# Attention and expert block: fp16 high/low tokens from the prologue on, fetched by transposing transfers

### What does this kernel compute?

```python
xn = (x - mean(x)) / sqrt(var(x) + 1e-5)
q = xn @ Wq.T
kv = xn @ Wkv_down.T                      # rank 64
k, v = kv @ Wk_up.T, kv @ Wv_up.T
attn = softmax(q @ k.T * 32 ** -0.5)      # per head, within a sequence of 256
a = (attn @ v) @ Wo.T
e = mod(floor(xn @ wr + br), 8)           # one expert for each token
f = relu(xn @ W1[e] + b1[e]) @ W2[e] + b2[e]
out = x + a + f
```

### What does the change do?

The normalised token goes to a passing float32 buffer (`xn_of`), and ScalarE rounds it to its fp16 high part, GpSimd (10 blocks) or VectorE (6 blocks, `LO_DVE`) subtracts for the low part, all before the transpose. The pairs lie in `xn16`. TensorE transposes eight 128x128 fp16 pieces for a block, and ScalarE (odd blocks) or VectorE (even blocks) copies them out of PSUM as they are. The scatter writes the pairs to `xsort`, now fp16 of twice the width; a group of four tiles comes back by one transposing transfer into `fT`, with three groups of room instead of two. The expert stage has no transpose and no token split of its own, three hidden buffers (`h32`) instead of two, and GpSimd's loop runs 12 tiles a turn instead of four. The row of maxima of unit u+1 is sent between the q and k parts of unit u+3. Two waits at the start of the expert stage change.

```diff
+    LO_DVE = (0, 3, 6, 9, 12, 15)
...
-    xsort = nc.dram_tensor("xsort", (NT * P, D), F32).ap()
+    xsort = nc.dram_tensor("xsort", (NT * P, 2 * D), F16).ap()
...
-        xn_all = sb("xn_all", [P, NC, D], F32)
-        xTh = sb("xTh", [D, NTOK], F16)
-        xTl = sb("xTl", [D, NTOK], F16)
+        xn16 = sb("xn16", [P, NC, 2, D], F16)
+        xT = sb("xT", [D, NC, 2, P], F16)
...
+        fT = xTf[:, 0:3072].rearrange("p (a s n) -> p a s n", a=3, s=2)
+        h32 = xTf[:, 5120:8192].bitcast(F32).rearrange("p (a n) -> p a n", a=3)
...
+        def xn_of(s):
+            if s < NSB - 4:
+                return xn32[:, NC - 16 + 4 * (s % 4):NC - 12 + 4 * (s % 4), :]
+            return vt[:, 1, 2 * (s % 2):2 * (s % 2) + 2, :].rearrange("p a (b d) -> p (a b) d", d=D)
+
+        def wait_home(engine, s):
+            if 4 <= s < NSB - 4:
+                wait_low(engine, s - 4)
+            if s >= NSB - 2:
+                wait_low(engine, s - 2)
+
+        def low_of(op, s, done):
+            hi, lo = (xn16[:, 4 * s:4 * s + 4, i, :] for i in range(2))
+            op(lo, xn_of(s), hi, ALU.subtract).then_inc(done, 1)
...
 # SyncE
                 part(32, 1, 3)
+                if between is not None:
+                    between()
                 if not k_first:
                     k_parts()
...
-                        load_stack(u + 3, k + 3)
-                    if not (last and k == 3):
+                        load_stack(u + 3, k + 3, between=lambda: load_max(u + 1, k + 1))
+                    elif not (last and k == 3):
                         load_max(u + 1, k + 1)
...
             def load_group(g):
-                sp.dma_start(xs[:, 4 * (g % 2):4 * (g % 2) + 4, :],
-                             xsort[4 * P * g:4 * P * (g + 1), :].rearrange("(c p) d -> p c d", p=P)
-                             ).then_inc(sp_ld[g % 2], 16)
+                if g >= 3:
+                    sp.wait_ge(pe_h, 4 * (g - 3) + 4)
+                sp.dma_start_transpose(fT[:, g % 3, :, :], xsort[4 * P * g:4 * P * (g + 1), :]).then_inc(sp_ld[g % 3], 16)
...
 # GpSimd
+            def low(s):
+                if s not in LO_DVE:
+                    pool.wait_ge(act_hi, s + 1)
+                    low_of(nc.gpsimd.tensor_tensor, s, pool_lo)
...
-                    in_=xn_all[:, j, :], in_offset=None).then_inc(pool_scat[g % 2], 16)
+                    in_=wf[:, j * 2 * D:(j + 1) * 2 * D], in_offset=None).then_inc(pool_scat[g % 2], 16)
...
 # ScalarE
-                nc.scalar.activation(xTh[:, s * SB:(s + 1) * SB], bank[2 + s % 3], ACT.Copy).then_inc(act_xTh, 1)
+                nc.scalar.activation(xTf[:, s * 2 * SB:(s + 1) * 2 * SB], bank[2 + s % 3].bitcast(F16), ACT.Copy
+                                     ).then_inc(act_xT, 1)
+
+            def high(s):
+                act.wait_ge(act_xn, s + 1)
+                act.wait_ge(pool_xn, s + 1)
+                if s >= NSB - 4:
+                    wait_low(act, s - 4)
+                nc.scalar.activation(xn16[:, 4 * s:4 * s + 4, 0, :], xn_of(s), ACT.Copy).then_inc(act_hi, 1)
...
 # VectorE
-            def low_T(s):
-                dve.wait_ge(act_xTh, s + 1)
-                cols = slice(s * SB, (s + 1) * SB)
-                V.tensor_tensor(xTl[:, cols], bank[2 + s % 3], xTh[:, cols], ALU.subtract).then_inc(dve_xTl, 1)
+            def low_xn(s):
+                if s in LO_DVE:
+                    dve.wait_ge(act_hi, s + 1)
+                    low_of(V.tensor_tensor, s, dve_lo)
+
+            def evac(s):
+                dve.wait_ge(pe_xT, s + 1)
+                V.tensor_copy(xTf[:, s * 2 * SB:(s + 1) * 2 * SB], bank[2 + s % 3].bitcast(F16)).then_inc(dve_xT, 1)
...
-                if t + 2 < NTC:
-                    tok_high(t + 2)
                 hid_high(t)
-                if t + 2 < NTC:
-                    tok_low(t + 2)
...
 # TensorE
-                for i in range(4):
-                    ins = nc.tensor.transpose(bank[2 + s % 3][:, i * P:(i + 1) * P], xn_all[:, s * 4 + i, :], ident[:])
+                for i in range(8):
+                    ins = nc.tensor.transpose(bank[2 + s % 3].bitcast(F16)[:, i * P:(i + 1) * P],
+                                              xn16[:, s * 4 + i // 2, i % 2, :], ident16[:])
...
-            def tok_T(t):
-                if t % 4 == 0:
-                    pe.wait_ge(sp_ld[t // 4 % 2], t // 8 * 16 + 16)
-                nc.tensor.transpose(bank[t % 2][:, 0:P], xs[:, t % 8, :], ident[:]).then_inc(pe_fT, 1)
...
-                pe.wait_ge(dve_fTl, t + 1)
+                if t % 4 == 0:
+                    pe.wait_ge(sp_ld[t // 4 % 3], t // 12 * 16 + 16)
+                fTh, fTl = (fT[:, t // 4 % 3, i, t % 4 * P:(t % 4 + 1) * P] for i in range(2))
...
-            pe.wait_ge(dve_max, 8 * (NU // 2 - 1) + LEAD + 8)
...
-                if t + 2 < NTC:
-                    tok_T(t + 2)
+                if t in (1, 2):
+                    pe.wait_ge(dve_on, NU - 2 + t)
```

More of the change, by code:

```diff
@@ L190, in attention_moe_block @@
         act_xn = sem("act_xn")
-        dve_xn = sem("dve_xn")
+        act_hi = sem("act_hi")
+        dve_lo = sem("dve_lo")
+        pool_lo = sem("pool_lo")
         pe_xT = sem("pe_xT")
-        act_xTh = sem("act_xTh")
-        dve_xTl = sem("dve_xTl")
+        act_xT = sem("act_xT")
+        dve_xT = sem("dve_xT")
         pool_xn = sem("pool_xn")
@@ L227, in attention_moe_block @@
         pool_scat = [sem(f"pool_scat{i}") for i in range(2)]
-        sp_ld = [sem(f"sp_ld{i}") for i in range(2)]
+        sp_ld = [sem(f"sp_ld{i}") for i in range(3)]
         sp_st = [sem(f"sp_st{i}") for i in range(2)]
-        pe_fT = sem("pe_fT")
-        dve_fTh = sem("dve_fTh")
         sp_b1 = sem("sp_b1")
         sp_w1 = [sem(f"sp_w1_{i}") for i in range(NB)]
-        dve_fTl = sem("dve_fTl")
         pe_h = sem("pe_h")
@@ L255, in unit_of, with wait_low, wait_xT @@
             return it * UPI + k
+        def xn_of(s):
+            if s < NSB - 4:
+                return xn32[:, NC - 16 + 4 * (s % 4):NC - 12 + 4 * (s % 4), :]
+            return vt[:, 1, 2 * (s % 2):2 * (s % 2) + 2, :].rearrange("p a (b d) -> p (a b) d", d=D)
+        def wait_low(engine, s):
+            if s in LO_DVE:
+                engine.wait_ge(dve_lo, LO_DVE.index(s) + 1)
+            else:
+                engine.wait_ge(pool_lo, sum(i not in LO_DVE for i in range(s + 1)))
+        def wait_xT(engine, s):
+            engine.wait_ge(act_xT if s % 2 else dve_xT, s // 2 + 1)
+        def wait_home(engine, s):
[6 more added lines that the diff above has]
+            op(lo, xn_of(s), hi, ALU.subtract).then_inc(done, 1)
         def four_banks(u, n):
@@ L319, in load_max, with load_stack @@
                 sp.dma_start(stk[96:97, k % 4, 1, :, :], mT[0:16, :]).then_inc(sp_mrow, 16)
-            def load_stack(v, k, k_first=False):
+            def load_stack(v, k, k_first=False, between=None):
                 def part(row, side, src):
@@ L528, in norm @@
                 pool.wait_ge(dve_ln, s // 4 + 1)
-                for ch in (4 * s + 2, 4 * s + 3):
-                    ins = nc.gpsimd.tensor_scalar(xn_all[:, ch, :], acc[:, ch, :], lnb[:, 3, ch:ch + 1],
+                wait_home(pool, s)
+                for i in (2, 3):
+                    ch = 4 * s + i
+                    ins = nc.gpsimd.tensor_scalar(xn_of(s)[:, i, :], acc[:, ch, :], lnb[:, 3, ch:ch + 1],
                                                   lnb[:, 4, ch:ch + 1], ALU.mult, ALU.add)
                 ins.then_inc(pool_xn, 1)
+            def low(s):
+                if s not in LO_DVE:
+                    pool.wait_ge(act_hi, s + 1)
+                    low_of(nc.gpsimd.tensor_tensor, s, pool_lo)
             def variance(q):
@@ L569, in biases @@
                 step(nc.gpsimd.tensor_tensor(b2s[32:32 + E, :], b2_f[32:32 + E], b2s[32:32 + E, :], ALU.subtract))
-            for s in range(4):
-                norm(s)
+            norm(0)
+            norm(1)
+            norm(2)
+            low(1)
+            norm(3)
+            low(2)
             router_weights()
@@ L575, in _ @@
             for s in range(4, NSB):
-                if s in (8, 12):
-                    variance(s // 4)
                 norm(s)
+                if s in (7, 11):
+                    variance((s + 1) // 4)
+                low(s - 1)
+            low(NSB - 1)
             step(nc.gpsimd.memset(sel[:], 0.0))
@@ L610, in hidden_low @@
                 pool.wait_ge(dve_hh, t + 1)
-                nc.gpsimd.tensor_tensor(hl[:, k, :], h32[:, k % 2, :], hh[:, k, :], ALU.subtract).then_inc(pool_hl, 1)
+                nc.gpsimd.tensor_tensor(hl[:, k % 4, :], h32[:, k % 3, :], hh[:, k % 4, :], ALU.subtract
+                                        ).then_inc(pool_hl, 1)
             def hidden_lows():
[L615 to L619, removed]
+                with pool.Fori(0, NTC // 12) as it:
+                    for k in range(12):
+                        hidden_low(it * 12 + k, k)
```

(46 more changed lines are left out.)

60 lines of the change are left out of this document (25 added, 35 removed).

### What did one profiled run look like?

How to read it: one execution, slowest core, us unless ns; L and a number is a source line. 1 busy time by engine, 2 the same in 40 slices (tenths; PEclk the granted TensorE clock), 3 DMA queues, 4 the chain that set the end, 5 groups by cost and what they waited for, 6 DMA issues and landing times.

```text
span 496.9 us, 15095 instructions
## 1 busy us (share of the span) xinstructions
PE 453.0 (91%) x4992; PEld 320.0 (64%) x4992; DVE 415.4 (84%) x883; ACT 345.8 (70%) x861; POOL 377.4 (76%) x399
## 2 busy tenths in 40 slices
PE   1768879999989899988999999997999999999996
PEld 1456445666646556567999989984666657656654
DVE  5997986888899998876888887885798898898985
ACT  3686465787677778767777777756687577767774
POOL 4754387888988988836777777766798988988973
PEclk9975799999999999999999999999999999999999
DMA  8992924466665788688887888835365656756522
GB/s 223 353 241 92 275 71 92 102 144 117 173 180 118 202 226 254 168 259 224 241 272 245 275 264 259 265 104 103 91 142 131 146 115 143 148 128 117 112 81 86
DMA packets 82826, 86.74 MB, mean 175 GB/s; under 512 B 10608, under 2 KB 66384, under 8 KB 82768
## 3 DMA queue, kind: packets, MB, share of 16 engines
q1 hardware_dynamic: 78672, 77.60, 57.7%
q0 software_dynamic: 4096, 8.40, 7.2%
HBM read 38.61 MB, written 22.04 MB: 122 GB/s over the span
## 4 chain that ended last, share of the span: by engine, by line
PE 35%; POOL 22%; issue 16%; DVE 15%; DMA 4%; ACT 4%; SPq 3%; POOLq 1%; ACTq 0%; DVEq 0%
POOL padd L611 12%; PE psum L1275 7%; PE psum L1310 7%; PE psum L1294 6%; DVE negm L1012 5%; POOL xsort L629 5%; POOL padd L664 4%; PE psum L1352 4%; PE psum L1325 3%; DMA stk<-mT 3%; PE psum L1223 2%; PE psum L1224 2%; PE psum L1225 2%; DVE split L936 2%; SPq L325 2%
## 5 line engine op out<-in xcount | busy, mean ns | idle before, releaser
L746 ACT ACTIVATE prob<-psum 128x512 f32<-128x512 f32 x256 | 150.1, 593 | 91.8 <-PE psum L1294 91.0
L1012 DVE TENSOR_REDUCE negm<-psum 128x2 f16<-128x512 f32 x256 | 170.4, 682 | 42.3 <-PE psum L1275 41.3
L664 POOL TENSOR_TENSOR padd<-prob 128x512 f32<-128x512 f32 x104 | 126.2, 1214 | 34.7 <-ACT prob L746 28.4
L1275 PE MATMUL psum<-stk 96*128 96x256 f16 x512 | 101.8, 282 | 11.8 <-DVE negm L1012 11.5
L611 POOL TENSOR_TENSOR padd<-xTl,padd 128x512 f16<-128x512 f32 x71 | 82.2, 1158 | 34.3 <-DVE padd L1122 34.3
L1294 PE MATMUL psum<-stk 97*128 97x256 f16 x512 | 97.7, 275 | 5.2 <-DMA stk<-mT 2.8
L816 ACT ACTIVATE xTl<-psum,xn_all 128x128 f32<-128x128 f32 x284 | 80.8, 368 | 29.7 <-POOL padd L611 20.2
L629 POOL DMA_INDIRECT xsort<-xn_all,pos x64 | 69.5, 1086 | 14.1 <-issue 13.3
L1275 PEld LDWEIGHTS psum<-stk 96*128 96x128 f16 x512 | 42.5, 99 | 53.0 <-DVE negm L1012 27.7
L644 POOL DMA_INDIRECT xn_all<-ysort,pos x64 | 65.7, 1027 | 13.0 <-issue 6.3
L1310 PE MATMUL psum<-prob,vt 128*32 128x256 f32 x1024 | 69.6, 390 | 0.0
(11 more groups left out here) (166 smaller groups left out, 881.6 us busy)
## 6 DMA issues: line engine op xcount, KB each, us to landing
stk<-split SPq DMA_DIRECT2D x192, 128.0 KB
xn_all<-wsplit SPq DMA_DIRECT2D x71, 258.0 KB, 4.6
xsort<-oT SPq DMA_DIRECT2D x9, 512.0 KB, 4.4
xTh<-xsort SPq DMA_DIRECT2D x18, 256.0 KB, 4.5
ysort<-xTh SPq DMA_DIRECT2D x18, 256.0 KB, 4.3
out<-acc SPq DMA_DIRECT2D x15, 256.0 KB
acc<-x SPq DMA_DIRECT2D x3, 1024.0 KB, 8.9
xn_all<-W SPq DMA_DIRECT2D x12, 256.0 KB, 3.9
```

Of the source, the lines that this page charges most:

```text
L664: nc.gpsimd.tensor_tensor(padd[:, bb, hs], prob[:, bb, hs, 0, :], prob[:, bb, hs, 1, :], ALU.add).then_inc(pool_add, 1)
L746: nc.scalar.activation(prob[:, bb, h, :, :].rearrange("p a c -> p (a c)"), bank[st_bank(u, n)], ACT.Exp, scale=SCALE).then_inc(act_exp, 1)
L1012: V.tensor_reduce(negm[:, k % 2, col:col + 2], bank[n % 2].rearrange("p (a c) -> p a c", a=2), AX.X, ALU.max, negate=True).then_inc(dve_ma ...
L1275: ins = mm(bank[n % 2][:, qc * T:(qc + 1) * T], stk[0:96, s, 1, h, t0 + qc * P:t0 + (qc + 1) * P], stk[0:96, s, 0, h, t0:t0 + T], start=Tr ...
```

### What were the times without the change?

| | |
|---|---|
| median of 3 runs | 498.61 us (497.72 to 499.25) |
| profiled execution | 498.71 us, span 496.9 us |
| busy: PE, DVE, ACT, POOL | 91%, 84%, 70%, 76% of the span |
| weight loads of PE (PEld) | 64%, overlapping PE |
| chain that ended last | PE 35%, POOL 22%, issue 16%, DVE 15%, DMA 4%, ACT 4% |
| hardware DMA queue | 77.60 MB, 57.7% of 16 engines |

### Did it help?

The edit cost 2.3% of the run time.

The changed kernel takes 509.55 us (median of 4 runs, 507.07 to 511.89), the kernel before 498.93 us beside it: 1.0231 times as long, 95% interval 1.0186 to 1.0276. The change costs about 11 us. The profiled execution of after took 511.89 us, span 509.1 us, the longest of its four, so what is read from it alone can be a few us above the median.

The account below looks back on a forecast made before the run. The prediction took TensorE to limit the expert stage, with the DMA engines doubtful. Its terms were 498.6 - 7 (tiles) + 2 (prologue) - 1 (maxima row) - 1 (stage entry) = 491.6 us, range 484 to 503.

Parts of the forecast that it names:

- about even: Prologue, VectorE: losing 16 subtractions of about 0.68 us and gaining 8 copies (1.1 us estimated) and 6 subtractions roughly balances.
- GpSimd with room: Prologue: GpSimd gets 10 subtractions of 1.16 us, 11.6 us, in 60 us where it has room.
- the longer chain: Prologue: a token block now passes normalise, round, subtract, transpose and evacuate in turn, for which 2 us were added.
- its 10 us: Expert stage, TensorE: removing the fp32 transpose of 0.14 us over 71 tiles could save about 10 us.
- the next limits allow it: Expert stage: GpSimd's 1.16 us subtraction and a looser wait by the third hidden buffer let TensorE still end last at 1.38 us.
- The term of -7 us: Expert stage tiles: the likely gain taken, between about 10 us possible and about 4 us if the transposed fetch doubles in cost.
- The doubtful part: Expert stage, DMA engines: busy 0.83 of the stage, 0.92 at 1.38 us, and the transposed fetch may cost more per byte.
- a doubled cost per byte: Expert stage: the transposed fetch adds 0.2 us, DMA asks 1.47 us a tile and the gain is about 4 us.
- The extreme that I named: Expert stage: transposing transfers at four times the time per byte, DMA about 1.9 us a tile, kernel about 520 us.
- Entering the expert stage: Start of the expert stage: without a transpose and two casts it saves 1 us more.
- The maxima row: Attention halves: sent ahead of the k parts, it saves at most the 2.8 us TensorE waited; 1 us taken.

### Why was the prediction wrong?

I forecast 491.6 us; the kernel took 509.55, against 498.93 before. Stage by stage, from the first transposed-score matmul, the first W1 product and the last W2 product of the profiled executions (that of the changed kernel was its slowest): the prologue was forecast at +2 us and took 10.9 more, the expert stage was forecast at -8 (7 for its tiles, 1 for its start) and took 7.4 more, and the two attention halves were forecast at -1 and took 6.1 less. Two steps failed, one in the prologue and one in the expert stage; against the kernel before, only the first shows in the total.

**The main cause: rounding ahead of the transpose made the prologue 10.9 us longer; the forecast added 2.** The prologue's first transposed-score matmul moved from 51.0 to 61.9 us. With the whole prologue of before put back (transposes in float32, the split behind them, its order and its room) and all else left changed, it came at 50.7 us and the kernel took 497.25 us, 0.9982 of before with an interval that contains 1. I had counted engine time, found VectorE "about even" and GpSimd with room, and put 2 us on the longer chain without working it out. By the forecast's own terms VectorE would have had 2 us more work (16 x 0.68 = 10.9 us less, 8 x 1.1 + 6 x 0.68 = 12.9 more). In fact it had less: the copies of 1024 fp16 elements from PSUM took 0.67 us on VectorE and not 1.1, as long as the subtraction of 512 elements from PSUM that they replace (0.68), and from 20 to 58 us VectorE's busy time fell from 34.87 to 26.87 us. (The Trainium skill, "VectorE: DVE Perf Modes", section "The perf-mode tier table", allows a copy out of PSUM up to twice the plain rate; the 0.67 us agree.) What a count can't show is that before, VectorE was busy 92% of that stretch and the others fed it, while after, no engine is busy above 77% and each waits for the next: from 20 to 60 us TensorE's transposes waited 13.0 us for the low parts (8.4 for GpSimd's subtractions, 4.6 for VectorE's), where they had waited for nothing before, and VectorE waited 6.0 us for ScalarE's rounding and not 2.2. A block now passes normalise, round, subtract, transpose, copy, over four engines that each work through a fixed order of instructions shared with other duties. On VectorE the first low part stands behind statistics that wait 2.4 us for x (a transfer), so the first transposes start at 14.62 and not 10.86 us; the weight products, the casts, the root and the scale hang behind them, and the fourth block's subtraction behind those: it is transposed 6.8 us late. After that each block takes 2.84 us, not 2.44. With all subtractions on VectorE the scores started at 61.2 us (508.29 us in all), with another order at the start at 60.2 (507.81), with both at 58.0 (506.63): about 4 us of the 10.9 are the start's order and who subtracts. The other 7 arose in the later blocks, but VectorE was 84% busy there with its added work, so how much of them is the longer way alone is not shown. Which leg sets that pace stays open.

**The expert stage: the transpose went, its 10 us did not come off.** The rows showed TensorE without a gap and 0.14 us of transpose in a tile of 1.52 us, and that was true. But a second loop of the same length stood behind it: GpSimd's subtraction, 1.16 us, and 0.36 us until the next may start. In that 0.36 us VectorE ends the cast which the subtraction needs. The cast took 0.43 us where no subtraction ran beside it. It took 0.54 us in the kernel before, where it began late in a subtraction, and 1.26 us in the changed one, where it began early in it, and in both it ended 0.28 us after the subtraction. So the period stayed 1.52 us, although the third hidden buffer let the cast begin earlier. With half of the subtraction left out the period was 1.38 us at best and 1.41 on average, and the kernel took 503.06 us, 6.5 less. My step "the next limits allow it: GpSimd's subtraction takes 1.16 us" took one instruction for the loop; the idle column beside it (34.3 us, ended by the cast) had the rest. The term of -7 us that rested on this step came to nothing: the 70 steps from the first tile's last W2 product to the last tile's took 105.9 us before and 106.7 after. (The Trainium skill, "SBUF — State Buffer", section "SBUF: two separate sides", says that GpSimd and VectorE share a pair of ports under an exclusive lock held for a whole instruction, for VectorE's two-port modes among others. By that rule the cast cannot go on before the subtraction ends; the trace agrees, as it finishes 0.28 us after the subtraction whether it began early or late.)

**The doubtful part, the transposing fetch, was not it.** I feared a doubled cost per byte and 1.47 us of DMA a tile. The fetch does load the queue: 105.5% of the 16 engines' time against 84.5% with plain transfers. That is some 0.32 us more a tile (0.21 of 1.52, an estimate), against the 0.2 us that I had put on a doubling. But a tile took 1.52 us with either kind, 507.89 us in all with plain ones, and 1.41 us with transposing ones when GpSimd allowed it. The busy share times the period, which I took for the least time of a tile, was no such bound: with half of GpSimd's subtraction left out it read 1.14 x 1.38 = 1.57 us at a period of 1.38 us. The extreme that I named, about 520 us from DMA (its own terms, 498.6 and 25, give more than 523), was the wrong way to be slower.

**A wait that the forecast did not have.** At the start of the expert stage TensorE stood still for 8.6 us in the profiled run (4.5 to 8.6 in the runs that left this alone), because SyncE's queue reached the last W2 transfers only at 235.4 us, behind fetches that take 1.25 us each to issue, W1 transfers and attention parts. Before, it waited 0.2 us. This wait is the bulk of what the expert stage lost. After it the granted clock was at its lower level for a while, 0.58 on average from 240 to 250 us and 1.00 before the change; what that adds was not isolated. With the last W2 transfers issued first the kernel took 506.11 us, 3.4 less by the medians (the intervals against before still overlap), and 3.3 us of waiting moved to W1.

**Small terms.** Entering the expert stage was forecast at 1 us. The first attention half got 2.3 us shorter, counted up to the first W1 product. Just ahead of that product, before, TensorE took 0.44 us for two token transposes and waited 1.65 us for VectorE's token split, which are gone; that this is the gain is argued, not isolated. The maxima row was forecast at 1 us; with it sent last again the kernel took 509.3 us, no measurable difference, though its waits came back. Of the second half's 3.8 us some 1 to 2 go with the row (160.1 us with the row last, 158.3 to 159.3 in the kernels with it early); what the rest is stays open. Together these gains pay for the expert stage's loss: with the prologue of before put back and all of them kept, the time was that of before. That is why only the prologue is left in the total.

### What carries over to other kernels?

When work is moved ahead of a step in a start-up stage, follow one block through every engine's fixed order and ask when the first result is there; busy sums did not show it here, where no engine was full. Before counting on an instruction's removal from a full engine, work out the whole loop of the next engine, its own instruction plus the idle time ahead of it and what ends that, and let a trial that halves that instruction say whether it holds the pace. A longer issue time on a queue that carries everything delays what is last in its order, so look at who is last.

### What did the runs show of the hardware?

- A VectorE cast of 128x512 from float32 to fp16 in SBUF took 0.43 us with no GpSimd instruction beside it and 1.26 us when it started 0.18 us into a GpSimd subtraction of 1.16 us: it ended 0.28 us after that one. Its mean went from 518 to 1175 ns with no change to the instruction.
- A transposing transfer of 256 KB (512 rows of 256 fp16) from HBM took 1.25 us to issue against 0.38 for a plain one, and 5.5 us to land (median) against 4.5. In the Trainium skill, "Advanced Engine Details and Errata", section "X-Bar Transpose (TRN2)", such transfers are as fast as plain ones; here the queue's share was 105.5% with transposing fetches and 84.5% with plain ones, for 3% more bytes, and the measurement decides.
- The share of the DMA engines can read above 1 (105.5% for one queue from 250 to 340 us, and 1.14 from 250 to 300 us with half of GpSimd's subtraction left out) without TensorE waiting for a transfer in that stretch: it was no sign of a limit here.
